# Projection, routing and feed-forward as one pipeline over eight token groups, with the gates applied ahead of the down products

### What does this kernel compute?

```python
x = layernorm(x + attention(x))              # 16 heads, rotary positions, biases, bf16 weights
xf = x.reshape(-1, 128)                      # 4096 tokens
shared = silu(xf @ shared_w1.T) * (xf @ shared_w2.T) @ shared_w3.T      # hidden width 512
scores = sigmoid(xf @ router_w.T)            # 8 experts
top_idx = top_k(scores + expert_bias, 2)
gates = scores * one_hot(top_idx).sum(axis=-2)
h12 = einsum('td,ehd->teh', xf, w12)         # routed width 128
h1, h2 = split(h12, 2, axis=-1)
h = silu(h1) * h2 * gates[:, :, None]
routed = einsum('teh,edh->td', h, w3)
x = layernorm(x + shared + routed)
```

### What does the change do?

The projection of a token group, its first normalisation, transpose and routing now run inside the feed-forward of the group before it; those of the first two groups run inside the last two heads of attention. Blocks are taken in the order shared, then experts. The gates of a group are transposed on TensorE, stored to DRAM, and read back eight times (once for each expert) as one row spread over all 128 partitions. GpSimd multiplies an expert's hidden block by them, so that all twelve down products of a token tile add up in one place of PSUM, and VectorE no longer multiplies by gates. The fixed row (from the value and output biases) is added by VectorE in place of a matmul for each tile, the router's three parts are one matmul, and the first normalisation moves from ScalarE to VectorE. The diff, cut to its core (declarations, the routing steps, the up product on VectorE, the last group's end and the removed lines are left out for the most part):

```diff
-CHAIN = NE + 3
+ORDER = [8, 9, 10, 11, 0, 1, 2, 3, 4, 5, 6, 7]
+TAIL = 8
+ROUTE_STEPS = 15
...
+        projected = ring[:, 1, 0:512]
+        flipped = ring[:, 1, 512:768].bitcast(BF16)
+        logits = ring[:, 1, 768:768 + 3 * GT * NE].rearrange("p (t a e) -> p t a e", t=GT, a=3)
+        row_c = ring[:, 1, 512:512 + D]
+        H = [(ring[:, 0, 0:512], ring[:, 0, 512:1024]), (pE[:, 0, :], pE[:, 1, :])]
+        Y = [pO[:], pE[:, 2, :]]
+        Y_LAST = [pE[:, 2, 0:D], pE[:, 0, 0:D], pE[:, 1, 0:D], ring[:, 0, 0:D]]
...
+            def spread_gates(G):
+                sp.wait_ge(gate_t_done, G + 1)
+                sp.dma_start(gates[G], gate_t[:]).then_inc(gate_stored, 16)
+                sp.wait_ge(gate_stored, G * 16 + 16)
+                for e in range(NE):
+                    if G:
+                        sp.wait_ge(gated, (G - 1) * NE + e + 1)
+                    row = gates[G, e * GT:(e + 1) * GT, :].rearrange("t p -> (t p)")
+                    sp.dma_start(gate_b[:, e, :], row.partition_broadcast(P)).then_inc(gate_in[e], 16)
+            for G in range(NG):
+                if G >= 2:
+                    store(G - 2)
+                spread_gates(G)
+            store(NG - 2)
...
+            def project(G, u):
+                if u == 0:
+                    for par in range(2):
+                        pe.wait_ge(turned[par], (G // 2 + 1) * PAIRS // 2 * 16)
+                    if G:
+                        pe.wait_ge(z_done, G)
+                    if G > 1:
+                        pe.wait_ge(gate_t_done, G - 1)
+                T = G * GT + u
+                o = projected[:, u * D:u * D + D]
+                for c in range(PAIRS):
+                    pe.matmul(o, attn_t[:, T // KT, c, T % KT * P:T % KT * P + P], wo[:, c, :],
+                              start=(c == 0), stop=False, skip_group_check=True)
+                mm = pe.matmul(o, ident[:], xtok[:, T, :], start=False, stop=True, skip_group_check=True)
+                if u == GT - 1:
+                    mm.then_inc(y_full, 1)
+            def x1_tr(G):
+                pe.wait_ge(x1_done, G + 1)
+                if G:
+                    pe.wait_ge(logit_done, G)
+                for u in range(GT):
+                    mm = pe.transpose(flipped[:, u * P:u * P + P], x1[:, G * GT + u, :], ident[:])
+                mm.then_inc(x1t_full, 1)
+            def router(G):
+                pe.wait_ge(r_split, 5)
+                pe.wait_ge(x1t_b, G + 1)
+                pe.wait_ge(x1t_r, G + 1)
+                for u in range(GT):
+                    mm = pe.matmul(logits[:, u, :, :].rearrange("p a e -> p (a e)"), x1Tb[:, u * P:u * P + P],
+                                   rw[:].rearrange("p a e -> p (a e)"), start=True, stop=True,
+                                   skip_group_check=True)
+                mm.then_inc(logit_full, 1)
...
+                    if g == NB * NH - 2:
+                        if s == 7:
+                            fixed_row()
+                        if s in (8, 10, 12, 14):
+                            project(0, s // 2 - 4)
+                    if g == NB * NH - 1:
+                        if s in (9, 11, 13, 15):
+                            project(1, (s - 9) // 2)
+                        if s == 10:
+                            pe.wait_ge(c_done, 1)
+                            x1_tr(0)
+                        if s == 14:
+                            router(0)
+            def ffn_up(G, c):
+                i = G * NBLK + c
+                for k in range(2):
+                    if i > 1:
+                        pe.wait_ge((silu_done, hid_done)[k], i - 1)
+                    b = 2 * ORDER[c] + k
+                    for part in range(2):
+                        mm = pe.matmul(H[c % 2][k], (w_hi, w_lo)[part][:, b, :], x1T[:, G % 2, :],
+                                       start=(part == 0), stop=(part == 1))
+                mm.then_inc(h_full, 1)
+            pe.wait_ge(w_split, 2)
+            ffn_up(0, 0)
...
+            def gates_tr(G):
+                pe.wait_ge(rt, (G + 1) * ROUTE_STEPS)
+                pe.wait_ge(z_done, min(G + 2, NG))
+                pe.matmul(projected[0:NE * GT, 0:P], gate[:].rearrange("p e t -> p (e t)"), ident_f[:],
+                          start=True, stop=True).then_inc(gate_full, 1)
+            def ready(G, c):
+                if c < NSH:
+                    pe.wait_ge(hid_done, G * NBLK + c + 1)
+                else:
+                    pe.wait_ge(gated, G * NE + c - NSH + 1)
+                if c == 0 and G > 1:
+                    pe.wait_ge(sum_done, G - 1)
+            def ffn_down(G, c):
+                ready(G, c)
                 for u in range(GT):
+                    mm = pe.matmul(Y[G % 2][:, u * D:u * D + D], hid[G % 2][c][:, u * P:u * P + P],
+                                   w3[:, ORDER[c], :], start=(c == 0 and u == 0), stop=(c == NBLK - 1),
+                                   skip_group_check=True)
+                if c == NBLK - 1:
+                    mm.then_inc(yp_full, 1)
...
+            for G in range(NG):
+                if G == 1:
+                    pe.wait_ge(ld_w3, 16)
+                for c in range(NBLK):
+                    if c == 0:
+                        pe.wait_ge(x1t_r, G + 1)
+                    if G or c:
+                        ffn_up(G, c)
+                    if G:
+                        ffn_down(G - 1, c)
+                    if 0 < G < NG - 1 and c < GT:
+                        project(G + 1, c)
+                    if c == 7:
+                        gates_tr(G)
+                    if G < NG - 1:
+                        if c == (8 if G else 5):
+                            x1_tr(G + 1)
+                        if c == (11 if G else 8):
+                            router(G + 1)
+            pe.wait_ge(silu_done, NG * NBLK)
+            pe.wait_ge(hid_done, NG * NBLK)
+            pe.wait_ge(sum_done, NG - 2)
+            for c in range(TAIL):
+                ready(NG - 1, c)
                 for u in range(GT):
+                    last_down(c, u)
+            for u in range(GT):
+                for c in range(TAIL, NBLK):
+                    if u == 0:
+                        ready(NG - 1, c)
+                    mm = last_down(c, u)
...
+            def sums_and_moments(G):
+                dve.wait_ge(y_full, G + 1)
+                dve.tensor_tensor(z[:], projected.rearrange("p (t d) -> p t d", t=GT),
+                                  crow[:].unsqueeze(1).to_broadcast([P, GT, D]), ALU.add).then_inc(z_done, 1)
+                dve.wait_ge(z_done, G + 1)
+                for u in range(GT):
+                    ins = dve.bn_stats(stat1[:, u, :], z[:, u, :])
+                ins.then_inc(stat1_done, 1)
+                dve.wait_ge(stat1_done, G + 1)
                 dve.memset(spacer[:], 0.0)
                 for u in range(GT):
+                    ins = dve.bn_aggr(mv1[:, u, :], stat1[:, u, :])
+                ins.then_inc(mv1_done, 1)
+                dve.wait_ge(mv1_done, G + 1)
+                dve.tensor_scalar(var1[:], mv1[:, :, 1], EPS, None, ALU.add).then_inc(var1_done, 1)
+            def normalise(G):
+                dve.wait_ge(rstd1_done, G + 1)
+                dve.scalar_tensor_tensor(shift1[:], mv1[:, :, 0], -1.0, rstd1[:], ALU.mult,
+                                         ALU.mult).then_inc(shift1_done, 1)
+                dve.wait_ge(shift1_done, G + 1)
                 for u in range(GT):
+                    ins = dve.tensor_scalar(x1[:, G * GT + u, :], z[:, u, :], rstd1[:, u:u + 1], shift1[:, u:u + 1],
+                                            ALU.mult, ALU.add)
+                ins.then_inc(x1_done, 1)
+            def x1tb_evac(G):
+                dve.wait_ge(x1t_full, G + 1)
+                dve.tensor_copy(x1Tb[:], flipped).then_inc(x1t_b, 1)
+            def add_logits(G):
+                dve.wait_ge(logit_full, G + 1)
+                dve.tensor_reduce(logit[:], logits.rearrange("p t a e -> p t e a"), AX.X,
+                                  ALU.add).then_inc(logit_done, 1)
...
+            def ends(G):
+                dve.wait_ge(yp_full, G + 1)
+                if G > 1:
+                    dve.wait_ge(stored[G % 2], G // 2 * 16)
+                dve.tensor_tensor(sum2[:, G % 2, :, :], Y[G % 2].rearrange("p (t d) -> p t d", t=GT),
+                                  x1[:, G * GT:(G + 1) * GT, :], ALU.add).then_inc(sum_done, 1)
+                dve.wait_ge(sum_done, G + 1)
                 for u in range(GT):
+                    ins = dve.bn_stats(stat2[:, u, :], sum2[:, G % 2, u, :])
+                ins.then_inc(stat2_done, 1)
+                moments(G + 1, 0, GT)
...
-                    for b in range(4):
-                        e = part * 4 + b
...
+            for G in range(NG):
+                for c in range(NBLK):
+                    up(G, c)
+                    if c == 0:
+                        if G:
```

(241 more changed lines are left out.)

260 lines of the change are left out of this document (57 added, 203 removed).

### Where does the old version spend its time?

How to read it: one execution, slowest core, us unless ns; L and a number is a source line. 1 busy time by engine, 2 the same in 40 slices (tenths; PEclk the granted TensorE clock), 3 DMA queues, 4 the chain that set the end, 5 groups by cost and what they waited for, 6 DMA issues and landing times.

```text
span 918.6 us, 21036 instructions
## 1 busy us (share of the span) xinstructions
PE 851.1 (93%) x8074; PEld 530.8 (58%) x8201; DVE 844.1 (92%) x1373; ACT 718.3 (78%) x1416; POOL 550.1 (60%) x334
## 2 busy tenths in 40 slices
PE   3899999999999999999999999999998799999995
PEld 1245555555555555555555555555557679999995
DVE  5989999999999999999999999999965589999997
ACT  2489999999999999999999999999994533333330
POOL 2788888878888888778888887788443100000000
PEclk9999999999999999999999999999999899999999
DMA  5253223332322233333222233333111000000000
GB/s 164 52 156 80 59 60 70 81 70 61 69 59 60 59 70 68 75 70 70 60 59 59 59 70 74 73 65 70 36 24 47 2 1 13 12 12 13 12 12 24
DMA packets 60533, 51.75 MB, mean 56 GB/s; under 512 B 42258, under 2 KB 46354, under 8 KB 60306
## 3 DMA queue, kind: packets, MB, share of 16 engines
q1 hardware_dynamic: 60434, 50.41, 23.9%
HBM read 6.08 MB, written 2.10 MB: 9 GB/s over the span
## 4 chain that ended last, share of the span: by engine, by line
PE 42%; ACT 24%; issue 22%; DVE 7%; POOL 2%; DMA 1%; SPq 1%; ACTq 0%; POOLq 0%; DVEq 0%
ACT prob L920 16%; PE ring L378 15%; PE pE L454 15%; PE pO L406 9%; ACT qk_raw L891 7%; DVE nmax L666 5%; PE ring L531 1%; PE pE L386 1%; POOL qk_cos L997 1%; ACT xT L949 1%; DMA qk_aug<-qk_aug 1%; POOL qk_swap L1001 0%; POOL qk_rope L1008 0%; DMA xT<-in_xT 0%; DVE stat L747 0%
## 5 line engine op out<-in xcount | busy, mean ns | idle before, releaser
L666 DVE TENSOR_REDUCE nmax<-ring 128x1 bf16<-128x1024 f32 x512 | 604.1, 1220 | 24.3 <-PE ring L378 24.3
L920 ACT ACTIVATE prob<-pE 128x512 bf16<-128x512 f32 x1024 | 554.8, 611 | 18.4 <-PE pE L454 8.3
L454 PE MATMUL pE<-qk_aug 128*128 128x512 bf16 x902 | 327.8, 381 | 29.8 <-ACT prob L920 17.4
L378 PE MATMUL ring<-qk_aug 128*128 128x512 bf16 x1019 | 310.5, 387 | 10.0 <-DMA qk_aug<-qk_rope 6.8
L406 PEld LDWEIGHTS pO<-vt,prob 128*128 128x128 bf16 x4096 | 198.5, 98 | 111.5 <-DVE o_sum L674 14.2
L406 PE MATMUL pO<-vt,prob 128*128 128x65 bf16 x4096 | 229.1, 194 | 0.9 <-DVE o_sum L674 0.4
L454 PEld LDWEIGHTS pE<-qk_aug 128*128 128x128 bf16 x1024 | 94.9, 97 | 84.0 <-ACT prob L920 62.5
L997 POOL TENSOR_TENSOR qk_cos<-qk_raw,cos 128x1024 bf16<-128x1024 bf16 x62 | 131.6, 2124 | 17.0 <-DVE qk_rope L661 12.5
L378 PEld LDWEIGHTS ring<-qk_aug 128*128 128x128 bf16 x1024 | 88.4, 98 | 91.7 <-DVE nmax L666 28.4
L1066 POOL TENSOR_TENSOR rstd<-var,power 128x4 f32<-128x4 f32 x16 | 16.1, 1009 | 203.9 <-DVE var L734 190.7
L1008 POOL TENSOR_TENSOR qk_rope<-qk_cos,qk_swap 128x1024 bf16<-128x1024 bf16 x62 | 131.6, 2123 | 10.8 <-POOL qk_swap L1001 5.4
(11 more groups left out here) (103 smaller groups left out, 791.6 us busy)
## 6 DMA issues: line engine op xcount, KB each, us to landing
qk_swap<-qk_raw SPq DMA_DIRECT2D x128, 128.0 KB, 2.3
qk_aug<-qk_rope SPq DMA_DIRECT2D x128, 128.0 KB, 2.4
out_dram<-arena SPq DMA_DIRECT2D x8, 256.0 KB, 2.3
raw_w<-in_w_upT SPq DMA_DIRECT2D x4, 384.0 KB, 3.4
qk_aug<-nmax_t SPq DMA_DIRECT2D x64, 2.0 KB
xtok<-in_xtok SPq DMA_DIRECT2D x1, 1024.0 KB
qk_aug<-qk_aug SPq DMA_DIRECT2D x62, 2.0 KB, 1.9
xT<-in_xT SPq DMA_DIRECT2D x1, 768.0 KB, 6.0
```

Source lines behind the costliest of these rows:

```text
L378: mm = pe.matmul(ring[:, r, half * 512:half * 512 + 512], q_aug[:, par, h, q * P:q * P + P], k_aug[:, par, h, half * 512:half * 512 + 512] ...
L454: pe.matmul(pE[:, at % SLOTS, :], k_aug[:, par, h, kt * P:kt * P + P], q_aug[:, par, h, qh * HALF:qh * HALF + HALF], start=True, stop=True ...
L666: dve.tensor_reduce(nmax[:, hp, q:q + 1], ring[:, r, :], AX.X, ALU.max, negate=True).then_inc(max_done, 1)
L920: act.activation(prob[:, s % PBUF, :], pE[:, at % SLOTS, :], ACT.Exp, scale=SCALE).then_inc(e_done, 1)
```

### How long did it take before?

| | |
|---|---|
| median of 3 runs | 920.35 us (918.15 to 921.72) |
| the profiled execution's own time | 920.72 us |
| its span | 918.6 us |
| TensorE busy with matmuls | 851.1 us (93%) |
| VectorE busy | 844.1 us (92%) |
| ScalarE busy | 718.3 us (78%) |
| GpSimd busy | 550.1 us (60%) |
| mean granted TensorE clock | 0.99 of full speed |

### What happened to the run time?

Run time went down by 1.0%.

The new kernel takes 909.92 us (median of 4 runs, 909.48 to 910.45), the kernel before 919.35 us beside it (918.15 to 921.72): a ratio of 0.9895, with a 95% interval of 0.9871 to 0.9918. It is faster by 9.4 us; 20 us were forecast. The profiled span went from 918.6 to 907.7 us; the profiled execution of the kernel before took 920.72 us, 1.4 us above its median, so spans differ by 10.9 us where medians differ by 9.4.

The account below looks back on a forecast made before the run. TensorE was taken to bound everything after attention; 693, 16, 148, 21.7, 10.5 and 6 us gave 895 us, and some 2 us between span and measured time plus 2 us for gate waits made 899 us, range 887 to 916.

Parts of the forecast that it names:

- the sum of the stretches after attention: From attention's end to the kernel's end: six stretches added up to a span ending at 895 us.
- TensorE as the bound: From the end of attention to the end, TensorE sets the pace: busy 40.00 of 40 us mid feed-forward, VectorE 38.22.
- the first up product at 693 us: Start of the feed-forward: first up products at about 693 us; the last copy of an attention sum ended at 693.0.
- group 0 at 16 us: First feed-forward group, ups only: about 16 us because VectorE also routes.
- six groups at 24.6 us: Middle feed-forward groups, each with another group's projection: 24.6 us each instead of 21.7, 148 us for six.
- the last group at 21.7 us: Last feed-forward group: 21.7 us, the time of a group of twelve blocks before the change.
- the last down products at 10.5 us: After the last group's blocks: its down products alone, about half of 21.7 us, 10.5 us.
- the end at 6 us: End of the kernel: about 6 us as before, where the last normalisation starts at 914.7 of 918.6 us.
- estimate of 2.9 us: Added per group: 36 projection products at about 0.054 us, 2.0 us; with transposes, logits and turning of gates 2.9 us.
- 2 us for waits on the gates: Gates through memory: 11 to 14 us, hidden under the next group's first blocks with little to spare; 2 us added.
- VectorE's work to fit under TensorE's: In each group VectorE loses eight gated additions a token tile, gains routing and first normalisation: estimated 21 us, under TensorE's.
- The strongest way to a slower kernel: Spreads and GpSimd's products end late; VectorE, waiting for square roots, stalls each group 4 us or more: 924 us or more.

### Why the prediction had the direction right and the size wrong

The forecast was 899 us, 20 us faster, with a range of 887 to 916; 909.9 us were measured, 9.4 us faster. The mechanism was right for the groups of the middle: TensorE's own work sets their time. The step that failed is the sum of the stretches after attention: each of its six terms was too small, by 12.5 us together, and one cost was put at nothing, VectorE's steps held up by GpSimd's products.

**The main cause of the outcome.** TensorE sets the pace after attention, in the kernel before and in the new one. The new kernel starts its first up product 30.3 us earlier (694.7 us against 725.0), since a projection stage in which TensorE's matmuls were busy for 24.9 of 33 us is gone. Six of the eight projections, with transposes, router products and the new turning of the gates, come back between up and down products, where TensorE is already full, and cost 19.9 us there (151.3 us against 131.4 for six groups). With 28 of a group's projection products left out and GpSimd's gating cut short, a group took 23.6 us instead of 25.1, which is those products' whole time (28 x 0.056 = 1.57 us). What stays as gain is mostly what lies under attention: with the projection of groups 0 and 1, and the normalisation, transpose and router of group 0, put behind attention, the first up product started 6.7 us later and the kernel took 916.7 us, 6.8 us more; that is 6.8 of the 9.4 us gained.

**TensorE as the bound: right.** The prediction read this from a stretch in which TensorE was busy for 40.00 of 40 us and VectorE for 38.22. Leaving out the gated additions of the kernel before took VectorE to 21.34 us and left the group at 21.8 us; the kernel took 914.8 us, 4.4 us less, and of the stretches from the first up product on only the last one, from the last up block to the end, got shorter, by 3.9 us.

**The sum: every term was too small.** The prediction put the first up product at 693 us (it came at 694.7), group 0 at 16 us (17.6), six groups at 24.6 us (25.2 in the mean, 3.3 us in all), the last group at 21.7 us (24.1, its last block taken as 1.8 us), the last down products at 10.5 us (12.6 from there to the end of the last one) and the end at 6 us "as now" (7.4; it was 7.6 in the kernel before, from the end of the last down product to the end of the span, so this term was misread). These misses add up to 12.5 us, and 895.2 + 12.5 = 907.7 us is the measured span. They have four kinds:

- *Work in a group.* An estimate of 2.9 us was made for what a group gets in addition; the trace shows four blocks with a projection of 2.38 us where a plain one takes 1.83, 0.5 us for the turning of the gates, and 0.5 us for transposes and router: 3.3 us or so. Nine projection products cost 0.55 us, not 0.49; put in a row behind attention, nine took 0.50 us, so 0.05 us a token tile comes with their place between up and down products.
- *VectorE held up by GpSimd.* The prediction added 2 us for waits on the gates and took VectorE's work to fit under TensorE's. Only one wait on the gates shows at TensorE, 0.5 us at the last group's last expert; that the 2 us covered a part of the miss is luck. The loss came another way: while GpSimd multiplies, small VectorE steps, above all those with both inputs in SBUF, take up to 1.22 us instead of 0.19, VectorE's next block comes late, and TensorE waits, in the last group for about 1.7 us (20.6 us to its last up block with short gate products, 22.3 with full ones). With GpSimd's products cut to 8 of 512 columns these steps were back at 0.19 us, the last group lost its waits, and the kernel took 905.5 us, 4.4 us less.
- *The end.* From the last up block on, the new kernel is only 2.3 us shorter (21.8 us against 24.2), although the gated additions, worth 3.9 us there by themselves, are gone. GpSimd's products took 1.65 us of this back: with them cut short the stretch took 20.2 us. The last tile's sum begins at 903.4 us, 3.1 us after its products, since VectorE finishes the other three tiles first.
- *The start.* Group 0 took 17.6 us, 2.0 us of them waits of TensorE for VectorE, which works there on group 0's routing and on group 1's normalisation. (The routing steps of a group lie in its own stretch; only its router products lie in the stretch before.) Why the first up product came 1.7 us late was not traced; with the same work ahead of it, three other executions put it at 693.7 to 694.8 us.

**The strongest way to a slower kernel: did not come.** It supposed that GpSimd's products end late and VectorE, waiting for square roots, stalls each group by 4 us. Groups 2 to 6 took 25.14 us with the full products and with the short ones. But the margin is thin: with 28 projection products a group left out and full gating, groups 2 to 6 took 24.0 to 25.2 us, 24.6 in the mean, where both cuts gave 23.6. So VectorE, held up by GpSimd, stands about half a microsecond behind TensorE's 25.1.

**What stays open.** The short products take away GpSimd's time and its reads of SBUF together. That GpSimd is busy is not enough: under its inverse square roots of 4 elements a partition, about 1.0 us long, 18 VectorE steps with two SBUF inputs kept their 0.18 or 0.19 us. But a long product that reads no SBUF was not tried, so that the reads themselves are the cause rests on which VectorE steps are stretched. What the other parts of the change give, such as the fixed row without matmuls and the router's three parts in one, was not measured apart, nor was the way of the gates through memory.

### What carries over to other kernels?

Work moved into a stretch where an engine is already full is paid there in full, so a pipeline across stages is worth only the idle and slow time of that engine in the stage that it removes, and what fits under another engine's bound. Price moved products with the rate that they have between others, and follow the first and the last group one by one, since that is where the new chain is bare. When work goes to GpSimd, look at what VectorE reads at the same time.

### What did the runs show of the hardware that was not expected?

- While GpSimd's products of two SBUF operands run (1.28 us each), a VectorE step on 32 elements with two SBUF inputs does not end before the product beside it: all 19 such steps that began under one ended 0.04 to 0.05 us after the end of that product, which made them 0.48 to 1.22 us long against 0.19. A step on a tile and a constant (4 or 32 elements) did the same in all 14 cases: 0.37 to 1.28 us against 0.17 or 0.18. A reduction beside it (one input) keeps its 0.19 us, and the product of a silu block in SBUF with one in PSUM its 0.68. The Trainium skill, "SBUF — State Buffer", section "Who interferes with whom", says that a VectorE instruction with two SBUF inputs contends with a GpSimd instruction that reads SBUF, that `tensor_scalar` can do so too when its operands allow a two-port mode, and that a reduction does not. By that rule the trace agrees for these products.
- GpSimd's inverse square root also reads SBUF, 4 elements a partition, and takes about 1.0 us. Under it no VectorE step with two SBUF inputs was held up (18 of them, 0.18 or 0.19 us each); one of them:

```profile
822.83 1.00 POOL L1119 TENSOR_TENSOR rstd<-var,power 128x4 f32<-128x4 f32 x1
822.95 0.19 DVE L901 TENSOR_TENSOR marks<-marks,order 128x32 f32<-128x32 f32 x1
```

- A GpSimd product of 128x512 with all operands in 32 bits took 1.28 us, where 1.05 us was measured for one with a 16-bit result. The second one also reads a smaller operand, 8 values a partition, so which of the two makes the difference is not shown.
- With the first groups' projection behind attention, TensorE waited 1.8 and 1.3 us for normalisation and transpose, and the granted clock of the stretch that followed was 0.72 in the mean (a mix of its two levels, 1.2 and 2.4 GHz). With those products under attention it was 1.00 in the same stretch.
